# Between two indirect transfers of a graph network kernel, GpSimd's sequencer increments a semaphore in place of a write of one column of zeros

## The chip, the cores and the metric

The kernel runs on one core of one Trainium2 chip. The metric is the device time of one execution in microseconds (us). The engines are named as in the profile: PE is TensorE (PEld its weight load), DVE is VectorE, ACT is ScalarE, POOL is GpSimd, SP is SyncE. A name with a "q" behind it (POOLq, DVEq) is the engine's sequencer.

## The reference

Four layers of a graph network with the normalisation ahead of each, on N = 100000 nodes of 64 floats and E = 50000 edges whose destinations are sorted:

```python
h = jnp.maximum(_layernorm(x, axis=-1), 0.0)
x = x + _L0_gnn_ref(h, edge_weight, edge_index, 2)      # two hops of sum over edges of w * x[src]
h = jnp.maximum(_layernorm(x, axis=-1), 0.0)
x = x + _L1_gnn_ref(h, edge_index, L1_gnn_W, L1_gnn_b)  # (A + I) normalised by degrees, times W
h = jnp.maximum(_layernorm(x, axis=-1), 0.0)
x = x + _L2_gnn_ref(h, edge_index, L2_gnn_W1, ...)      # relu((h + sum of h[src]) W1.T + b1) W2.T + b2
h = jnp.maximum(_layernorm(x, axis=-1), 0.0)
x = x + _L3_gnn_ref(h, src, dst, edge_attr_32, ...)     # message MLP per edge, sum by destination, update MLP
```

Every layer gathers rows by source, does something to them, and sums them by destination.

## The kernel before

The edges stand in 128 partitions by 392 columns. A unit is 14 columns (`G`), that is 128 x 14 rows of 64 floats; a step takes two units (`b` = 0 and 1), and 14 steps (`STEPS`) make one pass over the edges. Rows are fetched by an index and stored by an index with indirect transfers that POOL issues, one per column: 128 rows each, and each raises a semaphore by 16 when it has landed. All five engines run programs of their own that are written out by hand and meet at semaphores only, so each engine works in the order in which its program stands.

By the trace the span has these stages:

- 24 to 105 us: 56 gathers for the first four units (lines 944 to 947).
- hop0, 140 to 1358: the first hop of layer 0. POOL issues two scatter-adds (line 963) and two gathers (`gather`, line 926) in turn.
- hop1, 1373 to 2131: the second hop, scatter-adds alone (line 1000). These are in a loop with registers; each wait on a register's value goes through `Settled.wait_ge` (lines 116 to 119), which puts a `sem_inc` of POOL's sequencer behind it (line 119).
- s0, 2136 to 3020, and s1, 3094 to 4000: the source sides of layers 1 and 2 (lines 1012 to 1040). In each step POOL issues a burst of 28 gathers by `gather_spaced` (line 1027), from `xu` in s0 and from `table` in s1. Beside them PE, ACT and DVE run two lanes of dense work for all nodes (`dense_add`, lines 2204 to 2221, takes PE's products on DVE; `source_add`, line 2240, takes those of the edges). In s0 a unit of `ga` is free when DVE has centred it (line 2251, waited for at line 1024), in s1 when DVE has added it (line 2227).
- t, 4000 to 5864: the destination side of layer 2 and all of layer 3. Per step POOL issues 28 scatters to the output (`t_scatter`, transfer on line 1057, waiting for the unit's result at line 1053) and 28 gathers (`t_gather`, line 1048), so that a burst is up to 56 transfers long. PE turns operands (line 1093), multiplies (line 1100 and 1104) and does the products by row and by pair (lines 1117 to 1133); ACT copies PSUM out (line 1496 and 1674); DVE takes the first product of a step at line 2455.

`gather_spaced` and `t_scatter` put an instruction between transfers: POOL writes `spacer`, a column of 128 zeros (lines 935 and 1056), and that write raises `s_slot`; ahead of the next write POOL waits until `s_slot` has the number of writes so far. Nobody reads `spacer`, and no other engine waits for `s_slot`. These two functions make 1232 and 392 such writes. The gathers of hop0 and the scatter-adds of both hops are issued without one.

Of the kernel before, what the change touches and what calls it, by code (L numbers as in the profile page):

```python
# [5 lines left out]
P = 128  # L6
# [8 lines left out]
G = 14  # L15
# [142 lines left out]
def gnn(nc, x, src, dst, edge_attr, edge_weight, W1g, b1g, W2a, b2a, W2b, b2b, mW1, mb1, mW2, mb2, uW1, ub1,  # L158
        uW2, ub2, out):
    ctx = ExitStack()  # L160
    with ctx:
        def sb(name, shape, dt=F32):
            return ctx.enter_context(nc.sbuf_tensor(name, shape, dt))

        def sem(name):
            return ctx.enter_context(nc.semaphore(name))
# [103 lines left out]
        isl, osl = (pair(n, [P, G], I32) for n in ("isl", "osl"))  # L270
        isl_of = [*isl, *pair("isl_ahead", [P, G], I32)]
        hsum = sb("hsum", [P, D])
        spacer = sb("spacer", [P, 1])
        fix = sb("fix", [P, 2 * D])
        brd = sb("brd", [P, 3 * D])
        bz = sb("bz", [P, 2 * P])
# [102 lines left out]

        s_asked = sem("prep_operands_ready")  # L380
        s_answer = sem("prep_products_in_psum")
        s_slot = sem("pool_spacer_written")
        s_turned = sem("keys_turned")
        s_krow = sem("key_rows_ready")
        s_kept = [sem(f"edge_nodes_stored{b}") for b in range(2)]
# [186 lines left out]
        def tcol(i, b):  # L572
            return (U - 1 - b) * G - 2 * G * i
# [287 lines left out]
        def _(pool):  # L861
            after = Settled(pool, s_passed)
# [61 lines left out]
            def gather(o, table, idx, s, columns=range(G)):  # L924
                for g in columns:
                    nc.gpsimd.indirect_dma_start(  # L926
                        o[:, g, :], None, table, bass.IndirectOffsetOnAxis(idx[:, g:g + 1], 0)).then_inc(s, 16)


            def gather_spaced(o, table, index, c, s, spaced):  # L930

                for g in range(G):
                    if spaced + g:
                        after.wait_ge(s_slot, spaced + g)
                    nc.gpsimd.memset(spacer[:, :], 0.0).then_inc(s_slot, 1)  # L935
                    gather(o, table, index[:, c:c + G], s, (g,))
                return spaced + G

            after.wait_ge(s_node, 1)
            spaced = 0  # L940
# [5 lines left out]
            for u in range(4):  # L946
                spaced = gather_spaced(ga_of[u], x, dstc_i, u * G, f.got[u], spaced)
# [63 lines left out]
            for k, f in enumerate(sp_):  # L1011
# [7 lines left out]
                def body(i, first, spaced):  # L1019
                    for b in B2K if k == 0 else B2K[::-1]:  # L1020
                        if not first:

                            if k == 0:
                                after.wait_ge(*f.centred.at(i - 1, ("l", b)))
                            else:
                                after.wait_ge(*f.ga_free.at(i - 1, ("g", b)))
                        spaced = gather_spaced(ga[b], table, index, ecol(i, b), f.got[b], spaced)
                    return spaced

                for i in range(STEPS):  # L1030
                    spaced = body(i, i == 0, spaced)
# [12 lines left out]
            def t_gather(i, spaced, first=False):  # L1044
                for b in B2K:
                    if not first:
                        after.wait_ge(*tt.ga_free.at(i - 1, ("g", b)))
                    spaced = gather_spaced(ga[b], tables[1], ptr_i, tcol(i, b), tt.got_a[b], spaced)
                return spaced

            def t_scatter(i, spaced):
                for b in B2K:
                    after.wait_ge(*tt.o_ready.at(i, ("o", b)))
                    for g in range(G):
                        after.wait_ge(s_slot, spaced + b * G + g)
                        nc.gpsimd.memset(spacer[:, :], 0.0).then_inc(s_slot, 1)  # L1056
                        nc.gpsimd.indirect_dma_start(  # L1057
                            out, bass.IndirectOffsetOnAxis(out_idx[:, tcol(i, b) + g:tcol(i, b) + g + 1], 0),
                            acc[b][:, g, :], None,
                            bounds_check=nodes_max, oob_is_err=False).then_inc(tt.written[b], 16)  # L1060
                return spaced + 2 * G
# [3 lines left out]
            spaced = t_gather(0, spaced, True)  # L1065
            spaced = t_gather(1, spaced)
            spaced = t_gather(2, spaced)
            spaced = t_scatter(0, spaced)
            spaced = t_gather(3, spaced)
            for i in range(2, STEPS - 2):  # L1070
                spaced = t_scatter(i - 1, spaced)
                spaced = t_gather(i + 2, spaced)
            for i in (STEPS - 3, STEPS - 2):
                spaced = t_scatter(i, spaced)
# [1635 lines left out]
```

## Time and profile before

| what | before |
|---|---|
| median of 3 runs | 5870.67 us (5870.47 to 5885.45) |
| the profiled execution | 5866.17 us |
| its span | 5864.4 us |
| mean granted clock of PE | 0.72 |
| PE busy | 3750.8 us (64%) |
| DVE busy | 3029.5 us (52%) |
| ACT busy | 2015.4 us (34%) |
| POOL busy | 3480.0 us (59%) |

Busy time is what an engine spent in instructions of its own; the writing of descriptors for an indirect transfer is counted as POOL's, the transfer itself is the DMA engines'. In the column of releasers, "issue" means that the engine waited for nothing that the profile shows, and "remote" that the wait ended at nothing recorded just before it on this core; the chain calls such a piece "another core or an unknown queue". The kernel has one core only.

### The profile page before, as it was taken

What the parts mean: (1) busy time and instruction counts of PE and PEld (TensorE: products, weight loads), DVE (VectorE), ACT (ScalarE), POOL (GpSimd) and SP (SyncE); (2) the same over time, 40 slices, a digit from 0 to 9 for tenths busy, and PEclk for the clock granted to TensorE, in tenths of its full rate; (3) what the DMA queues carried; (4) which work ended last, traced back from release to release, by engine and by line L of the source; (5) the groups of instructions that cost most, each with busy time, mean ns of one, the idle gap of its engine ahead of it and who ended that gap; (6) DMA issues with size and microseconds to landing.
All of it is one profiled execution on the core that took longest, in us unless ns stands there. A gap on an engine that the chain in (4) does not pass through costs nothing. (4 is left out here: it accounts for less than half of the span.)

```text
span 5864.4 us, 62199 instructions
## 1 busy us (share of the span) xinstructions
PE 3750.8 (64%) x18706; PEld 3003.9 (51%) x18706; DVE 3029.5 (52%) x7232; ACT 2015.4 (34%) x5132; POOL 3480.0 (59%) x4405
## 2 busy tenths in 40 slices
PE   3776666676999956556666666662566555666564
PEld 2544444446899954444455555552445444545453
DVE  4644444444656546566664666654454434554452
ACT  2454344441111114334444444431333323433242
POOL 5888888887888865544533544454445554445534
PEclk7776666765555557778788778876787777878786
DMA  8222223224444422222221333223121111221110
GB/s 287 50 51 51 51 51 61 43 38 80 84 86 86 86 30 87 81 89 82 88 95 55 109 123 111 102 98 135 57 85 55 59 56 54 72 71 55 59 54 17
DMA packets 335500, 452.20 MB, mean 77 GB/s; under 512 B 208111, under 2 KB 233301, under 8 KB 334740
## 3 DMA queue, kind: packets, MB, share of 16 engines
q1 hardware_dynamic: 159268, 361.69, 17.2%
q0 software_dynamic: 176000, 87.72, 11.4%
q8 instruction: 109, 1.79, 0.1%
q14 instruction: 123, 1.01, 0.1%
HBM read 258.41 MB, written 225.53 MB: 83 GB/s over the span
## 5 line engine op out<-in xcount | busy, mean ns | idle before, releaser
L926 POOL DMA_INDIRECT ga<-table,ptr_i x784 | 778.3, 993 | 150.0 <-issue 136.8
L1000 POOL DMA_INDIRECT xu<-acc,osl x392 | 626.9, 1599 | 142.8 <-issue 109.9
L935 POOL MEMSET spacer<- 128x1 f32 x1232 | 143.6, 117 | 889.3 <-DVE us L2227 409.1
L1205 PE MATMUL tp<-xw,cc 128*128 128x394 f32 x784 | 410.1, 622 | 329.4 <-DVE cc L2011 236.5
L1128 PE MATMUL mm<-bias,rows 128*128 128x455 bf16 x392 | 161.3, 411 | 608.1 <-ACT vt L1496 445.0
L1242 PE MATMUL tp<-us,wide 128*128 128x64 f32 x1568 | 416.8, 422 | 88.5 <-DVE us L2139 50.4
L1057 POOL DMA_INDIRECT out_x<-acc,out_idx x392 | 429.4, 1095 | 74.0 <-issue 69.8
L1205 PEld LDWEIGHTS tp<-xw,cc 128*128 128x128 f32 x784 | 139.9, 218 | 586.8 <-issue 303.7
L926 POOL DMA_INDIRECT ga<-xu,map_idx x392 | 394.1, 1005 | 77.4 <-issue 75.0
L1242 PEld LDWEIGHTS tp<-us,wide 128*128 128x128 f32 x1568 | 380.0, 332 | 93.2 <-DVE us L2139 50.6
L1255 PE MATMUL tp<-acc,wide 128*128 128x64 f32 x1560 | 423.3, 427 | 0.8
L1056 POOL MEMSET spacer<- 128x1 f32 x392 | 54.8, 140 | 617.2 <-DVEq L80 617.2
L1128 PEld LDWEIGHTS mm<-bias,rows 128*128 128x128 bf16 x392 | 56.5, 144 | 660.9 <-ACT vt L1496 450.8
L1255 PEld LDWEIGHTS tp<-acc,wide 128*128 128x128 f32 x1560 | 371.9, 329 | 20.8 <-ACT acc L1558 5.6
L963 POOL DMA_INDIRECT hop_even<-acc,osl x196 | 322.8, 1647 | 95.5 <-issue 57.3
L1190 PE MATMUL tp<-us,wide 128*128 128x64 f32 x1568 | 339.6, 420 | 58.6 <-DVE us L1928 58.6
L1190 PEld LDWEIGHTS tp<-us,wide 128*128 128x128 f32 x1568 | 335.2, 331 | 64.1 <-issue 64.0
L963 POOL DMA_INDIRECT hop_odd<-acc,osl x196 | 324.3, 1654 | 60.9 <-issue 57.9
L1558 ACT ACTIVATE acc<-tp,h 128x64 f32<-128x64 f32 x392 | 102.0, 311 | 692.7 <-PE tp L1255 538.7
L1100 PE MATMUL mm<-cc,u1s 128*128 128x512 f32 x448 | 242.3, 672 | 124.8 <-ACT cc L1585 54.7
L1496 ACT COPY vt<-tp 128x896 f32<-128x896 f32 x196 | 171.4, 905 | 410.1 <-remote 252.3
L1093 PE MATMUL mm<-ident,wide 128*128 128x128 f32 x1176 | 197.5, 322 | 171.0 <-DVE wide L2218 92.7
(376 smaller groups left out, 9771.6 us busy)
## 6 DMA issues: line engine op xcount, KB each, us to landing
wide<-xu SPq DMA_DIRECT2D x84, 448.0 KB
zx<-key_rows SPq DMA_DIRECT2D x28, 896.0 KB
out_x<-wide SPq DMA_DIRECT2D x56, 448.0 KB
table<-acc SPq DMA_DIRECT2D x56, 448.0 KB, 2.5
xf<-xs SPq DMA_DIRECT2D x56, 448.0 KB
wide<-table SPq DMA_DIRECT2D x56, 448.0 KB
xu<-in_x SPq DMA_DIRECT2D x25, 1000.0 KB
hop_even<-zeros SPq DMA_DIRECT2D x1, 12544.0 KB
```

The lines of the kernel that those rows point to most:

```text
L926: nc.gpsimd.indirect_dma_start(o[:, g, :], None, table, bass.IndirectOffsetOnAxis(idx[:, g:g + 1], 0)).then_inc(s, 16)
L963: nc.gpsimd.indirect_dma_start(hop[odd], bass.IndirectOffsetOnAxis(osl[b][:, g:g + 1], 0), acc[b][:, g, :], None, compute_op=ALU.add).then ...
L1000: nc.gpsimd.indirect_dma_start(xu, bass.IndirectOffsetOnAxis(osl[b][:, g:g + 1], 0), acc[b][:, g, :], None, compute_op=ALU.add).then_inc(f ...
L1057: nc.gpsimd.indirect_dma_start(out, bass.IndirectOffsetOnAxis(out_idx[:, tcol(i, b) + g:tcol(i, b) + g + 1], 0), acc[b][:, g, :], None, bo ...
L1093: t = nc.tensor.transpose(o[0:w, j * P:j * P + P], blk, ident[:, :])
L1100: t = nc.tensor.matmul(o[:, c:c + n], weights, flat(src_)[:, c:c + n], start=True, stop=extra is None)
L1128: nc.tensor.matmul(o[:, at:at + HB * C], rows3[:, :], bias[:, k, 0:HB * C], start=True, stop=False)
L1190: t = nc.tensor.matmul(o[:, g * D:g * D + D], equal[b][:, c, (g % 2) * P:(g % 2) * P + P], us[b][:, c, :], start=n == 0, stop=n == 1)
L1205: f.key_row.raise_by(nc.tensor.matmul(tp[1][:, at:at + KEYS], reach[:, g * P:g * P + P], key_steps, start=True, stop=True), ("g", b, g))
L1242: t = nc.tensor.matmul(o, equal_run[:, 2 * q + n, mine:mine + P], us[b][:, 2 * q + n, :], start=n == 0, stop=alone and n == 1)
L1255: t = nc.tensor.matmul(o, equal_run[:, c, 2 * P + mine:3 * P + mine], passed[:, c, :], start=False, stop=n == 1)
L1496: f.copied.raise_by(nc.scalar.copy(flat(vt[b]), tp[b][:, 0:W]), (n, b))
```

## The change

In both functions the wait for `s_slot` and the write of `spacer` give way to `pool.sem_inc(s_slot, 1)`, an instruction of POOL's sequencer. It stands where the write stood: ahead of each of the 1624 transfers. The waits for data that stood ahead of a unit's first write (lines 1024, 1026, 1047 and 1053) now stand ahead of its first increment. The tile `spacer` goes, and the semaphore has another name. No order of work changes on any engine.

```diff
--- before.py
+++ after.py
@@ -270,7 +270,6 @@
         isl, osl = (pair(n, [P, G], I32) for n in ("isl", "osl"))
         isl_of = [*isl, *pair("isl_ahead", [P, G], I32)]
         hsum = sb("hsum", [P, D])
-        spacer = sb("spacer", [P, 1])
         fix = sb("fix", [P, 2 * D])
         brd = sb("brd", [P, 3 * D])
         bz = sb("bz", [P, 2 * P])
@@ -379,7 +378,7 @@
 
         s_asked = sem("prep_operands_ready")
         s_answer = sem("prep_products_in_psum")
-        s_slot = sem("pool_spacer_written")
+        s_slot = sem("pool_transfers_spaced")
         s_turned = sem("keys_turned")
         s_krow = sem("key_rows_ready")
         s_kept = [sem(f"edge_nodes_stored{b}") for b in range(2)]
@@ -930,9 +929,7 @@
             def gather_spaced(o, table, index, c, s, spaced):
 
                 for g in range(G):
-                    if spaced + g:
-                        after.wait_ge(s_slot, spaced + g)
-                    nc.gpsimd.memset(spacer[:, :], 0.0).then_inc(s_slot, 1)
+                    pool.sem_inc(s_slot, 1)
                     gather(o, table, index[:, c:c + G], s, (g,))
                 return spaced + G
 
@@ -1052,8 +1049,7 @@
                 for b in B2K:
                     after.wait_ge(*tt.o_ready.at(i, ("o", b)))
                     for g in range(G):
-                        after.wait_ge(s_slot, spaced + b * G + g)
-                        nc.gpsimd.memset(spacer[:, :], 0.0).then_inc(s_slot, 1)
+                        pool.sem_inc(s_slot, 1)
                         nc.gpsimd.indirect_dma_start(
                             out, bass.IndirectOffsetOnAxis(out_idx[:, tcol(i, b) + g:tcol(i, b) + g + 1], 0),
                             acc[b][:, g, :], None,
```

## Rows read from the trace of the kernel before

**Rows 1.** Windows by stage: us of window, busy us of each engine (instructions), granted clock, DMA share, GB/s.

```profile
140.00:1260.00 1120.00, 765.09 (x2818) 510.57 (x2817) 517.83 (x1605) 491.97 (x1866) 913.01 (x680) 0.69 0.29 49
1373.00:2130.00 757.00, 702.54 (x3110) 677.88 (x3110) 442.18 (x1646) 101.44 (x390) 626.95 (x392) 0.50 0.45 79
2130.00:3020.00 890.00, 507.30 (x2599) 389.16 (x2599) 534.38 (x935) 351.33 (x735) 440.25 (x786) 0.77 0.24 82
4000.00:5864.00 1864.00, 1036.06 (x6219) 844.41 (x6218) 829.06 (x1708) 601.64 (x1102) 920.95 (x1616) 0.77 0.20 62
```

**Rows 2.** Chain that ended last, window 4000:5864: shares by line.

```profile
by line: another core or an unknown queue 35.3%; issue 12.3%; PE mm L1100 10.7%; PE mm L1131 5.1%; ACT vt L1496 4.9%; PE tp L1093 4.1%; PE mm L1119 3.1%; PE mm L1104 2.9%; DVE zx L1944 2.9%; ACT sq L1485 1.8%; PE mm L1128 1.6%; ACT zx L1501
```

**Rows 3.** Costliest groups of the page, the column writes: busy, mean ns | idle before, releaser.

```profile
L935 POOL MEMSET spacer<- 128x1 f32 x1232 | 143.6, 117 | 889.3 <-DVE us L2227 409.1
L1056 POOL MEMSET spacer<- 128x1 f32 x392 | 54.8, 140 | 617.2 <-DVEq L80 617.2
```

**Rows 4.** Waits, window 4000:5864: engine, line, releaser: us in total, times, longest.

```profile
DVE mean_row L2455 <- remote: 511.7, 13, 47.1
ACT xf L1674 <- remote: 354.5, 40, 29.0
POOL spacer L935 <- remote: 41.2, 40, 2.3
```

**Rows 5.** Timeline of PE, window 4677:4721: start, duration, instruction [idle before <-releaser].

```profile
4678.39 0.32 PE L1093 MATMUL tp<-ident,xw 128*128 128x128 f32 x1 [0.89 <-issue]
4720.22 0.56 PE L1128 MATMUL mm<-bias,rows 128*128 128x455 bf16 x1 [41.51 <-ACT vt L1496]
```

**Rows 6.** Timeline of ACT, window 4676:4721.

```profile
4704.55 0.53 ACT L1674 COPY xf<-mm 128x448 f32<-128x448 f32 x1 [24.19 <-remote]
4719.26 0.91 ACT L1496 COPY vt<-tp 128x896 f32<-128x896 f32 x1 [14.18 <-remote]
```

**Rows 7.** Waits of DVE, window 2130:4000.

```profile
DVE mean_row L2208 <- remote: 290.5, 15, 25.5
DVE xw L2240 <- remote: 122.1, 12, 17.0
DVE wide L2218 <- remote: 37.9, 10, 10.7
```

**Rows 8.** Timeline of POOL, window 2258:2330, the two ends of a burst.

```profile
2259.35 0.10 POOL L935 MEMSET spacer<- 128x1 f32 x1 [29.18 <-DVE xc L2251]
...
2295.25 0.95 POOL L926 DMA_INDIRECT ga<-xu,map_idx  x1 [0.19 <-issue]
2326.26 0.10 POOL L935 MEMSET spacer<- 128x1 f32 x1 [30.07 <-DVE xc L2251]
```

**Rows 9.** Timeline of DVE, window 2270:2330.

```profile
2272.02 1.09 DVE L2218 TENSOR_TENSOR wide<-wide,mm 128x896 f32<-128x896 f32 x1 [0.81 <-PE mm L1119]
...
2299.81 0.17 DVE L2208 SCALAR_TENSOR_TENSOR mean_row<-st,mm 128x14 f32<-128x14 f32 x1 [21.33 <-remote]
```

**Rows 10.** Waits of ACT, window 140:2130.

```profile
ACT acc L1558 <- PE tp L1255: 538.7, 166, 5.5
```

**Rows 11.** Timeline of POOL, transfers without a write between them, two windows.

```profile
338.88 1.02 POOL L926 DMA_INDIRECT ga<-in_x,isl  x1 [0.31 <-issue]
340.20 0.97 POOL L926 DMA_INDIRECT ga<-in_x,isl  x1 [0.30 <-issue]
...
1604.87 1.56 POOL L1000 DMA_INDIRECT xu<-acc,osl  x1 [0.30 <-issue]
```

**Rows 12.** Instructions of line 119: duration ns, smallest, median, largest; first and last start.

```profile
L119 POOLq EVENT_SEMAPHORE  x390: 17/17/17, 1422.6 to 2122.1; - x195
```

**Rows 13.** Timeline of POOL, window 3100:3104, transfers with a write between them.

```profile
3101.40 0.95 POOL L926 DMA_INDIRECT ga<-table,ptr_i  x1 [0.19 <-issue]
3102.35 0.11 POOL L935 MEMSET spacer<- 128x1 f32 x1
3102.65 0.95 POOL L926 DMA_INDIRECT ga<-table,ptr_i  x1 [0.19 <-issue]
```

## The prediction

> **What bounds the kernel now.** I read the windows by stage first. No engine is full over the span, and the stages differ [rows 1]: in hop0 and hop1 POOL is busy for 913.01 of 1120 us and 626.95 of 757 us, more than four fifths, and it sets the pace. In s0 the busiest engine is DVE with 534.38 of 890 us (60%), in t it is PE with 1036.06 of 1864 us (56%). So something other than an engine's work ends last there, and the change touches mainly these stages: all but 56 of its 1624 places lie in s0, s1 and t.
>
> The chain of waits says what it is. In t 35.3% of it, 658 us of 1864, has no owner on this core [rows 2]. POOL isn't it: in t it stood idle for 617.2 us ahead of the first column write of a burst of scatters, waiting for their data [rows 3]. The view of waits has the same piece from the other side [rows 4]: DVE waited 511.7 us in 13 pieces, about 39 us each, ahead of the first product of a step, and ACT 354.5 us ahead of its copies of messages, all "remote". What they wait for is PE's product. Look at one such place: PE finished its last turn at 4678.71 and then stood for 41.51 us, until ACT had copied [rows 5]; but ACT did its copies at 4704.55 and 4719.26, after "remote" waits of 24.19 and 14.18 us [rows 6], though PE had nothing left to do since 4678.71. PE had worked, and the news of it came up to 40 us late. Everybody then waits for everybody: PE for ACT, DVE for PE, POOL for the data.
>
> The same stands in s0 and s1, in smaller pieces [rows 7]: DVE waited 290.5 us in 15 pieces for products of the dense lanes and 122.1 us in 12 for those of the edges. One burst of POOL shows when. It runs from 2259.35 to 2296.20, 36.85 us, and then POOL is idle for 30.07 us until DVE has freed the buffers [rows 8]. DVE is served within 0.81 us of idleness at 2272.02, 12.7 us into the burst; its wait of 21.33 us begins at 2278.48, 19.1 us into it, and ends at 2299.81, 3.6 us after POOL's last gather [rows 9]. In hop0 and hop1, where POOL is busier than anywhere, there is no such wait: ACT's largest wait there is the ordinary one, for PE, 538.7 us in 166 pieces of at most 5.5 us [rows 10]. What hop0 and hop1 lack is the column write between transfers. Two differences go with it, which I can't part by this trace: their transfers come in pairs with waits for semaphores between the pairs, and a pair in hop1 has two increments of the sequencer ahead of it. So my reading is: **a long run of write, transfer, write, transfer on POOL holds up the news of PE's work.** How it does so the trace doesn't show.
>
> **The change part by part.** It takes out 1624 waits and 1624 writes on POOL and puts in 1624 increments of its sequencer.
>
> *The writes themselves.* They were busy for 143.6 and 54.8 us, 117 and 140 ns each [rows 3]. That isn't what the change gains. Two transfers without a write between them stand 0.30 us apart, in hop0 as in hop1 [rows 11]; an increment of the sequencer ahead of the pairs of hop1 took 17 ns and the distance is 0.30 us with it [rows 12]. With a write between them the distance is 0.30 us too: a gather ends at 3102.35, the write takes 0.11 and the next gather starts at 3102.65 [rows 13]. The write lies within a gap that is there anyway. From start to start a spaced gather takes 1.25 us, and one of hop0 0.97 + 0.30 = 1.27 us. So each transfer gains nothing or loses 0.02 us. In s0 and s1 POOL's burst is part of the loop: 784 x 0.02 = 16 us more. In t POOL has 617.2 us of idleness to take it in, so nothing. The bounds of this term: 0, if the gap isn't longer by anything, and 1624 x 0.08 = 130 us, if each transfer takes the longer of hop0's two, 1.02 + 0.31 = 1.33 us [rows 11], and all of it shows. I take 16.
>
> *The news of PE's work in t.* At most the 658 us of the chain go, at least nothing. When they go, other things come last: POOL's 56 transfers a step, 56 x 1.27 = 71 us, and PE's work, 1036.06 / 14 = 74 us of 133 us, both with ordinary waits around them. I take two thirds: 439 us. It leaves 1864 - 439 = 1425 us, 102 us a step, of which PE would be busy for 73%; hop0, where POOL is the bound, has 82%, and t's round from POOL through DVE, PE and ACT back to POOL is longer.
>
> *The same in s0 and s1.* At most DVE's three waits go, 290.5 + 122.1 + 37.9 = 450 us [rows 7]; at least nothing. The loop here also has POOL's burst in it, of which 30 us a step run without DVE, and PE's real work falls due in the same time. I take half: 225 us.
>
> *Other parts.* 41.2 us of POOL's own waits, 40 times "remote" ahead of a write in t [rows 4], go with the wait for `s_slot`; POOL is idle there for longer, so I count nothing. The 56 first gathers lie ahead of hop0 and lose 56 x 0.02 = 1 us: nothing. The tile's 128 x 1 floats cost nothing in either direction. Hop0 and hop1 don't change.
>
> The sum goes against the profiled execution's 5866.17 us, which stands 0.08% below the median of the runs, 5870.67: 5866 - 439 - 225 + 16 = **5218 us**. If both terms went whole it would be 5866 - 658 - 450 = 4758 us.
>
> **The rivals.** *A, the news is late for another reason,* such as the transfers alone, their length of run, or PE itself. Then only the distance changes: 5866 + 16 = **5882 us**, no difference that a measurement of this kernel can tell (about 0.3%, 18 us). For it: a write of 117 ns in every 1.25 us is little to hold up an engine for 20 us, and the runs in s0 and t are longer than in the hops. Against it: POOL's share of busy time in the hops is far higher, with no late piece. The Trainium skill speaks for A ("TensorE: Matmul & The Clock Gate", section "The cost: per-tile semaphore tail"): each increment at the end of a matmul is one write of a register, and these follow each other at about 26.3 ns apiece. By that rule PE's news would be out in well under a microsecond whatever POOL does, the waits would be something else, and the time would be A's 5882 us. The 24.19 us behind an idle PE [rows 6] do not look like that.
>
> *B, the increment is no spacer.* A sequencer can run ahead of its engine: then it issues all 28 increments and transfers of a burst without a stop, while the wait for the former write kept it within one transfer of the engine. If what holds up PE's news is a run of transfers queued on POOL, the hold begins at the burst's start and not, as now, between 12.7 and 19.1 us into it [rows 9]. Each of the 27 bursts of s0 and s1 after the first would hold DVE for 12.7 us more: 343 us, and 5866 + 343 + 16 = **6225 us**. The point that decides is whether DVE still gets a product in a burst's first 12.7 us. For it: this is the one thing that the wait for `s_slot` does. Against it: in hop1 the sequencer's increments stood among transfers and nothing was late. The Trainium skill bears on this rival ("Perfetto Trace Analysis", section "DMA Instruction — SWDGE (GPSIMD)"): the sequencer is ready for the next instruction once it has pushed the transfer into the wait queue. By that, the increments may be executed before the transfers ahead of them and would space nothing, as B has it; a sequencer's instruction of 17 ns among transfers [rows 12] is as far as the trace agrees.
>
> **How the numbers follow.** My forecast has 0.52, A 0.28, B 0.20. The forecast is faster by far more than 0.3% in all its range. A is split: 0.17 within 0.3%, 0.05 faster (a part of POOL's own waits and of a few late pieces goes), 0.06 slower (the 0.08 us a transfer shows in part). B is slower. So faster 0.57, same 0.17, slower 0.26. The range goes from 4800, where both terms go almost whole (4758), to 6000, which takes in A with its dearer gap (5866 + 130 = 5996) and leaves B out. The forecast's own range is 4800 to 5650, at the upper end with a third of its gain (5866 - 221 = 5645).
>
> **What would show it.** In the profile after, right: no group on lines 935 and 1056; POOL's transfers still 0.30 us apart; the "remote" waits of DVE at lines 2455 and 2208 and of ACT at line 1674 reduced to ordinary ones that name PE; the chain's part without owner in t well under 10%; POOL's idleness ahead of the scatters shorter. A is right if these waits stay at about 500 and 290 us. B is right if DVE's waits in s0 begin at the start of a burst and their sum grows by some 340 us. The prediction is wrong if the waits go and the stages don't get shorter: then what came next, PE's or POOL's round, was just as long.

## The result

| | before | after |
|---|---|---|
| median, 26 runs each | 5859.45 us (5840.28 to 5885.68) | 5898.86 us (5870.43 to 5938.95) |
| ratio, 95% interval | 1 | 1.0061 [1.0045, 1.0077] |
| the profiled execution, its span | 5866.17, 5864.4 us | 5921.96, 5919.7 us |
| granted clock of PE | 0.72 | 0.716 |

The changed kernel is 0.6% slower: a small loss where a gain of 11% was forecast. It is spread over three stages. The windows of the kernel before, cut where POOL's first gather of s0, s1 and t begins (columns as in [rows 1]):

```profile
2136.60:3093.80 957.20, 560.19 (x2901) 429.26 (x2901) 594.67 (x1044) 393.68 (x823) 441.18 (x787) 0.78 0.24 82
3093.80:4075.10 981.30, 601.15 (x3360) 482.99 (x3361) 583.21 (x991) 380.82 (x778) 452.54 (x788) 0.77 0.30 106
4075.10:5864.40 1789.30, 1023.48 (x6141) 833.08 (x6139) 782.28 (x1615) 592.27 (x1088) 894.08 (x1569) 0.77 0.19 59
```

and the same stages of the kernel after:

```profile
2135.90:3111.70 975.80, 564.24 (x2903) 430.53 (x2904) 594.77 (x1047) 393.14 (x823) 402.38 (x395) 0.77 0.24 81
3111.70:4103.80 992.10, 594.72 (x3362) 476.75 (x3361) 582.65 (x988) 380.51 (x777) 398.93 (x396) 0.77 0.30 105
4103.80:5919.70 1815.90, 1012.85 (x6139) 824.86 (x6137) 782.76 (x1614) 591.92 (x1088) 800.19 (x786) 0.76 0.19 58
```

They are 18.6, 10.8 and 26.6 us longer, together 56 us for the 55 us between the two spans. POOL has less work in them (the writes are gone), everybody else the same, and the stages are longer all the same: idleness grew. The page's groups of POOL show it, beside [rows 3]:

```profile
L925 POOL DMA_INDIRECT ga<-table,ptr_i x784 | 768.2, 980 | 712.1 <-DVE us L2223 425.0
L1053 POOL DMA_INDIRECT out_x<-acc,out_idx x392 | 424.7, 1083 | 815.6 <-DVEq L80 695.3
```

The wait for the scatters' data, which now stands ahead of the scatters themselves, is 695.3 us in place of 617.2. The timeline of POOL in a burst:

```profile
2264.38 0.94 POOL L925 DMA_INDIRECT ga<-xu,map_idx  x1 [0.30 <-issue]
2265.63 0.94 POOL L925 DMA_INDIRECT ga<-xu,map_idx  x1 [0.31 <-issue]
```

Transfers stand 0.30 us apart without the write, as they did with it [rows 13]: 1.25 us from start to start, before and after. The news of PE is as late as it was. ACT's "remote" waits from 2130 us on come to 1162 us, after 1021 (sums over its rows). The waits in t (window 4000:5919), beside [rows 4], first DVE's, then ACT's:

```profile
DVE mean_row L2451 <- PE mm L1129: 425.4, 22, 45.8
...
DVE mean_row L2451 <- remote: 132.1, 3, 49.8
```

```profile
ACT xf L1670 <- remote: 364.4, 39, 34.6
```

Of DVE's 425.4 us the profile now names PE as the releaser. One such place shows what that means: PE's timeline, then ACT's, then DVE's (window 4717:4772).

```profile
4717.83 1.70 PE L1089 MATMUL tp<-ident,xw 128*128 128x128 f32 x14
4766.50 0.56 PE L1124 MATMUL mm<-bias,rows 128*128 128x455 bf16 x1 [46.97 <-ACT vt L1492]
...
4770.16 0.53 PE L1129 MATMUL mm<-wg,vt 128*128 128x65 f32 x2
```

```profile
4750.84 0.53 ACT L1670 COPY xf<-mm 128x448 f32<-128x448 f32 x1 [30.45 <-remote]
4765.54 1.71 ACT L1492 COPY vt<-tp 128x896 f32<-128x896 f32 x2 [14.17 <-remote]
```

```profile
4770.72 0.17 DVE L2451 SCALAR_TENSOR_TENSOR mean_row<-st,mm 128x14 f32<-128x14 f32 x1 [45.76 <-PE mm L1129]
```

PE's last turn ended at 4719.53, and ACT's copy of it began at 4765.54, 46.0 us later: that is the late news. PE stood idle for that copy; then it made DVE's product, which ended at 4770.69, and DVE began 0.03 us later. So DVE's wait of 45.76 us is no late news in itself, it is for a PE that ACT had held up. Most of the 511.7 us of [rows 4] is of this kind too: in those 13 waits DVE starts 115.5 us in all behind the end of PE's last product. In the kernel before, at the place of [rows 5], the product ended at 4724.19 and DVE's wait of 41.62 us 2.4 us later:

```profile
4723.86 0.33 PE L1133 MATMUL mm<-wg,vt 128*128 128x65 f32 x2
```

```profile
4726.55 0.17 DVE L2455 SCALAR_TENSOR_TENSOR mean_row<-st,mm 128x14 f32<-128x14 f32 x1 [41.62 <-remote]
```

The chain's part without owner in t stands at 36.6%, after 35.3% [rows 2]:

```profile
by line: another core or an unknown queue 36.6%; PE mm L1096 11.1%; issue 9.2%; PE mm L1127 6.2%; ACT vt L1492 4.7%; PE tp L1089 4.0%; PE mm L1115 3.4%; PE mm L1100 3.4%; DVE zx L1940 2.8%; PE mm L1124 1.9%; ACT zx L1497 1.8%; PE mm L1129 1
```

### The profile page after: what moved, and what is told of

Read it like the earlier page. It is cut to its first block and busy times, and to the rows that moved or that the text cites. A ratio compares the mean times of both kernels' runs of the same rounds, so it can differ in the third digit from the quotient of the medians.

```text
span 5919.7 us, 62089 instructions
## 1 busy us (share of the span) xinstructions
PE 3736.5 (63%) x18706; PEld 2992.1 (51%) x18706; DVE 3028.5 (51%) x7232; ACT 2012.6 (34%) x5132; POOL 3290.8 (56%) x2781
## 5 line engine op out<-in xcount | busy, mean ns | idle before, releaser
L1053 POOL DMA_INDIRECT out_x<-acc,out_idx x392 | 424.7, 1083 | 815.6 <-DVEq L80 695.3
L1581 ACT COPY cc<-mm 128x896 f32<-128x896 f32 x168 | 151.1, 901 | 461.7 <-remote 252.0
L1089 PEld LDWEIGHTS mm<-ident,wide 128*128 128x128 f32 x1176 | 171.4, 175 | 261.1 <-issue 191.0
```

What stands on the lines that cost most here:

```text
L1053: nc.gpsimd.indirect_dma_start(out, bass.IndirectOffsetOnAxis(out_idx[:, tcol(i, b) + g:tcol(i, b) + g + 1], 0), acc[b][:, g, :], None, bo ...
L1089: t = nc.tensor.transpose(o[0:w, j * P:j * P + P], blk, ident[:, :])
```

## The experiments

The kernel before took between 5771 and 5883 us (medians) on the chips that the experiments ran on, so each is given as a ratio to the kernel before on its own chip. "Distance" is from the start of one transfer of a burst to the start of the next, the usual one of the gathers; the scatters of t stand some 0.04 us further apart. The letters L, R and P in the expectations are theories of what holds up PE's news: L the length of an uninterrupted run of transfers, R their rate, P something in PE's own program.

| kernel | ahead of each transfer | distance, us | ratio to before |
|---|---|---|---|
| before | 1 write, wait, increment by the write | 1.25 | 1 |
| after | 1 increment | 1.25 | 1.0061 [1.0045, 1.0077] |
| e1_bare | nothing | 1.25 | 0.992 [0.9895, 0.9946] |
| e5_inc2 | 2 increments | 1.25 | 1.0325 [1.0294, 1.0357] |
| e15_write_inc2 | 2 increments, 1 write | 1.25 | 1.0381 [1.0354, 1.0409] |
| e10_lag | 1 write, wait for the 14th before | 1.25 | 1.0009 [0.9981, 1.0037] |
| e9_oneinc3 | 3 writes, 1 wait | 1.27 | 0.9985 [0.9966, 1.0004] |
| e6_run14 | nothing; each 14 wait for landing | 1.25, a stop per 14 | 0.9201 [0.9146, 0.9256] |
| e2_run4 | nothing; each 4 wait for landing | 1.25, a stop per 4 | 0.9069 [0.9041, 0.9097] |
| e7_writes2 | 2 writes, 2 waits | 1.36 | 0.8877 [0.8836, 0.8918] |
| e11_alternate | 2 and 3 in turn | 1.36, 1.52 | 0.8429 [0.8402, 0.8455] |
| e8_writes3 | 3 writes, 3 waits | 1.52 | 0.853 [0.8498, 0.8561] |
| e13_inc_first | 2 increments, 3 writes | 1.52 | 0.8531 [0.8515, 0.8547] |
| e14_mix | 3 in s0 and s1, 2 and 3 in t | 1.52; 1.36, 1.52 | 0.8443 [0.8424, 0.8462] |
| e3_writes4 | 4 writes, 4 waits | 1.68 | 0.8726 [0.8699, 0.8752] |
| e12_writes3_inc2 | 3 writes, 2 increments behind | 2.08 | 1.0006 [0.9991, 1.0021] |

### Does the increment space anything? (e1_bare)

```diff
-                    pool.sem_inc(s_slot, 1)
                     gather(o, table, index[:, c:c + G], s, (g,))
```

and the same in `t_scatter`.

> Neither write nor increment between transfers. Theory 1 (the increment spaces nothing: it runs ahead on the sequencer): the same as the changed kernel, 0.6% above the kernel before, some 5895 us, and the same late news of PE (DVE's waits of 100 us and more at its first products, remote). Theory 2 (an increment does space a little): slower than the changed kernel, above 5950 us.

Measured: 5829.85 us, 0.992 [0.9895, 0.9946], so 0.8% *faster* than the kernel before and 1.4% faster than the changed one. Both theories missed: the increment doesn't space, and it isn't free; without it the kernel gets better. The late news stays: ACT's "remote" waits from 2130 us on are 772 us, less than the 1021 of the kernel before but far from none, and DVE's wait at its first product in t is 517.2 us.

### Is it the run, the rate, or PE? (e2_run4, e3_writes4, e4_few)

e2_run4, from the bare kernel, in both functions:

```diff
+            sent, last = {}, []
+
+            def apart(s, g):
+                if g % 4 == 0 and last:
+                    after.wait_ge(*last[-1])
+                sent[id(s)] = sent.get(id(s), 0) + 16
+                last.append((s, sent[id(s)]))
...
+                    apart(s, g)
                     gather(o, table, index[:, c:c + G], s, (g,))
```

> Neither write nor increment; before each 4th transfer of a unit POOL waits until the transfers so far have landed. Theory L (the length of an uninterrupted run is what holds up PE's news): the remote waits of DVE and ACT go as in hop0, chain piece without owner in the last stage from 36% to under 10%, time 5000 to 5400 us although each wait for a landing costs POOL some 2 us. Theory R (the rate of transfers does it): the waits shrink with the mean rate, by a third to a half, 5500 to 5750 us. Theory P (PE's own program does it, not POOL): 5850 to 6000 us.

Measured: 5327.92 us, 0.9069 [0.9041, 0.9097], in theory L's range and below R's. DVE and ACT have 2.9 us of remote waits left from 2130 us on, where the kernel before has 2024.6 (the sum over their rows). What bounds it now is what was put in; of POOL's waits from 2130 us on:

```profile
POOL ga L924 <- DMA ga<-table,ptr_i: 451.5, 208, 6.2
...
POOL ga L924 <- DMA ga<-xu,map_idx: 247.7, 109, 4.5
POOL out_x L1060 <- DMA out_x<-acc,out_idx: 230.4, 98, 5.9
```

e3_writes4, from the kernel before (in `t_scatter` likewise):

```diff
-                    if spaced + g:
-                        after.wait_ge(s_slot, spaced + g)
-                    nc.gpsimd.memset(spacer[:, :], 0.0).then_inc(s_slot, 1)
+                    for w in range(4):
+                        if spaced + g + w:
+                            after.wait_ge(s_slot, 4 * (spaced + g) + w)
+                        nc.gpsimd.memset(spacer[:, :], 0.0).then_inc(s_slot, 1)
```

> Four writes of the column between two transfers, each waiting for the one before it, so that transfers stand some 1.0 us apart in place of 0.30 us and a burst of 28 takes some 55 us in place of 36. Theory R (rate): PE's news is prompt, remote waits of DVE under 100 us in all, and the time falls below 5700 us though the bursts are longer. Theory L (length of run): the news is late for the whole longer burst, 6200 us or more. Theory P: 5870 to 6100 us.

Measured: 5131.68 us, 0.8726 [0.8699, 0.8752]: POOL does four times the writes, each burst is a third longer, and the kernel is 13% faster. Theory R said this; L and P are out, L because these bursts aren't interrupted at all. That e2 had come out in L's range is no contradiction: its stops make the mean distance as great as four writes do and greater (below), and what R was given there was sized too low. e4_few agrees from the other side: with `for g in range(2)` for the 14 of a unit, and the counts that are waited for made to fit, it leaves out 12 of the 14 transfers of a unit and with them rows of the result; no wait in it ends remote.

> Only 2 of the 14 transfers of each unit are issued in the source sides and in the last stage (gathers and scatters); the other rows stay what they were. Theories L and R: no remote waits, 4500 to 5100 us. Theory P: remote waits stay, 5600 us or more.

Measured: 4523.18 us, one run. As work runs there on rows that were not fetched, it is no more than a rough floor for what these stages take beside their transfers.

### Where does it turn? (e6_run14, e7_writes2, e8_writes3, e11_alternate)

e6_run14 is e2_run4 with `g % 14`; e7 and e8 are e3 with two and three writes; e11 has `for w in range(2 + g % 2)`.

> As the kernel that waits for landings before each 4th transfer, but before each 14th: runs of 14 at full rate (17.5 us), one stop of some 2 us between. Theory R (the mean rate decides): 1.25 + 1.75/14 = 1.38 us a transfer, nearly the full rate, so the news stays late in most bursts, 5600 us or more. If instead a run shorter than some length is free whatever its rate: near the 5330 us of runs of 4.

> Two writes of the column, each waiting for the one before it: some 0.15 us more between transfers, 1.40 us from start to start. Theory R with a gradual effect: between one write (5870) and four (5130), about 5550 us. Theory R with a sharp point: either near 5870 (still overloaded) or, already free, about 5000 us, since POOL's bursts are shorter than with four writes.

> Three writes: some 1.53 us from start to start. If the news of PE is prompt here too, POOL's bursts are shorter than with four writes by 0.14 us x 1568 = 220 us in the stages concerned, of which most shows since POOL is the bound there: 4950 to 5050 us. If the news is late again: 5200 to 5600 us.

> Two and three writes in turn: some 1.44 us from start to start in the mean. Two writes gave 0.888 of the kernel before with late news, three 0.853 without. If the point from which PE's news is prompt lies below 1.44 us: 0.83 to 0.85, as POOL is the bound with three writes. If above: between 0.855 and 0.888.

Measured: 5323.42, 5130.76, 4924.69 and 4944.2 us (ratios above, the last on another chip). Timelines of POOL in s1, with two writes:

```profile
3001.28 0.94 POOL L926 DMA_INDIRECT ga<-table,ptr_i  x1
3002.21 0.27 POOL L936 MEMSET spacer<- 128x1 f32 x2
3002.64 1.30 POOL L926 DMA_INDIRECT ga<-table,ptr_i  x1
```

and with three:

```profile
3002.88 0.95 POOL L926 DMA_INDIRECT ga<-table,ptr_i  x1
3003.82 0.43 POOL L936 MEMSET spacer<- 128x1 f32 x3
3004.40 1.75 POOL L926 DMA_INDIRECT ga<-table,ptr_i  x1
```

The distance is 1.36 us in the one and 1.52 in the other. The remote waits of DVE and ACT from 2130 us on come to 649 us at 1.36, 305 us with 1.36 and 1.52 in turn, and to nothing at 1.52; to 981 us in runs of 14 at 1.25 with a stop, and to 2.9 us in runs of 4. The stops were longer than the 1.75 us that the expectation of e6 counts with (in e6 the transfers on both sides of one start at 3022.76 and 3027.80 us). So here is the mean distance as the traces have it, over all transfers of s0, s1 and t that start less than 8 us apart, slow ones and stops included:

| kernel | mean distance, us | remote waits of DVE and ACT, us |
|---|---|---|
| before | 1.36 | 2025 |
| e9_oneinc3 (below) | 1.43 | 1911 |
| e6_run14 | 1.47 | 981 |
| e7_writes2 | 1.50 | 649 |
| e11_alternate | 1.61 | 305 |
| e8_writes3 | 1.67 | 0 |
| e3_writes4 | 1.80 | 0 |
| e2_run4 | 1.91 | 2.9 |

So the mean distance decides, roughly, whether it is made by writes or by stops. e6's time came out where theory R had not put it (5600 us or more), near that of runs of 4 (0.920 for 0.907), but for another reason: half of the late waits are left and the stops are fewer. e7 was expected at 5550 or at the ends; at 5131 us it gained more than a straight line between one write and four gives. In e8's view of waits DVE's largest are now ordinary ones, which end with the work that they name:

```profile
DVE acc L2426 <- PE mm L1121: 153.7, 20, 24.0
DVE st L2410 <- ACT sq L1487: 90.8, 52, 7.1
DVE us L2229 <- DMA ga<-table,ptr_i: 57.4, 12, 14.8
```

and its stages, cut as above, are 708, 742 and 1358 us for 957, 981 and 1789:

```profile
2123.90:2832.00 708.10, 507.71 (x2902) 390.35 (x2903) 594.88 (x1046) 392.62 (x823) 532.90 (x1571) 0.89 0.36 111
2832.00:3574.00 742.00, 551.25 (x3361) 451.33 (x3362) 579.26 (x989) 380.85 (x777) 558.11 (x1572) 0.86 0.42 140
3574.00:4931.50 1357.50, 989.11 (x6140) 788.39 (x6138) 785.89 (x1614) 589.82 (x1088) 1077.43 (x3135) 0.85 0.26 78
```

With the waits gone PE is also granted more clock, 0.89 for 0.78 in s0, and its 2900 or so matmuls there take 508 us for 560, which may be part of the gain. The chain of e8 from 2100 us on says what is late next: POOL, with 34.0 + 14.3 + 10.4 + 4.5 = 63%.

```profile
by line: POOL ga L926 34.0%; POOL out_x L1059 14.3%; issue 13.9%; POOL spacer L936 10.4%; POOL spacer L1058 4.5%; PE mm L1102 3.3%; PE mm L1121 1.9%; PE mm L1133 1.3%; DVE acc L1946 1.1%; ACT zx L1595 0.8%; PE mm L1095 0.6%; DMA ga<-xu,map_
```

That is why four writes are slower than three: POOL is most of the chain, and of 0.16 us more for each of 1568 transfers, 251 us, 113 us show (0.8726 less 0.853, of 5777 us).

### Is it the writes, or the distance? (e9_oneinc3)

```diff
+                    nc.gpsimd.memset(spacer[:, 0:1], 0.0)
+                    nc.gpsimd.memset(spacer[:, 1:2], 0.0)
+                    nc.gpsimd.memset(spacer[:, 2:3], 0.0).then_inc(s_slot, 1)
-                    nc.gpsimd.memset(spacer[:, :], 0.0).then_inc(s_slot, 1)
```

> Three writes ahead of each transfer, to three columns, with one wait and one increment in all, not three. If the time that POOL's engine is taken up between transfers is what relieves PE: with some 1.5 us from start to start no late news of PE, as with three waits and increments, 4900 to 4960 us (0.853 of the kernel before). If the writes run closer together and the distance is under 1.4 us: late news, 5100 to 5500 us. If the waits and increments of the three matter by themselves: away from the 0.853 at the same distance.

Measured: 5861.89 us, 0.9985 [0.9966, 1.0004]. The timeline of POOL:

```profile
3100.49 0.95 POOL L926 DMA_INDIRECT ga<-table,ptr_i  x1 [0.15 <-issue]
3101.43 0.12 POOL L935 MEMSET spacer<- 128x1 f32 x1
3101.46 0.12 POOL L936 MEMSET spacer<- 128x1 f32 x1
3101.49 0.12 POOL L937 MEMSET spacer<- 128x1 f32 x1
3101.76 0.94 POOL L926 DMA_INDIRECT ga<-table,ptr_i  x1 [0.15 <-issue]
```

Three writes without waits follow each other 0.03 us apart and fit into the gap that is there anyway; the distance is 1.27 us, and the time is that of one write. So a write neither holds up PE's news nor helps it: it is the waits between writes that make the distance, and the distance that counts. The size of the loss at this distance was taken too low in the expectation (5100 to 5500).

### What does an increment cost? (e5_inc2, e10_lag, e12_writes3_inc2, e13_inc_first, e15_write_inc2)

e5_inc2 is the changed kernel with the line `pool.sem_inc(s_slot, 1)` twice.

> Two increments of the sequencer ahead of each transfer in place of one. Bare transfers measured 0.992 of the kernel before, one increment 1.006. If an increment by itself adds to what holds up PE's news: slower again by a like step, 5950 us or more (1.015 to 1.02). If the difference between bare and one increment came from something else (where the waits for data stand): 5880 to 5910 us as with one.

Measured: 5965.57 us, 1.0325 [1.0294, 1.0357]: bare, one, two go 0.992, 1.006, 1.033. There were two readings: the increments themselves, or the sequencer that issues increments and transfers ahead of its engine once the wait for the write is gone (rival B). e10_lag lets the sequencer run ahead with the write in place:

```diff
-                    if spaced + g:
-                        after.wait_ge(s_slot, spaced + g)
-                    nc.gpsimd.memset(spacer[:, :], 0.0).then_inc(s_slot, 1)
+                    if spaced + g >= G:
+                        after.wait_ge(s_slot, spaced + g - G + 1)
+                    nc.gpsimd.memset(spacer[:, g:g + 1], 0.0).then_inc(s_slot, 1)
```

> One write and one increment a transfer as in the kernel before, but each wait is for the write 14 transfers earlier, so that POOL's sequencer can run ahead. If the sequencer running ahead (rival B of the prediction) is what makes one increment slower than one write: slower than the kernel before, by 0.5% to 1.5%. If it plays no part: 0.995 to 1.005.

Measured: 5866.22 us, 1.0009 [0.9981, 1.0037]. Running ahead costs nothing that shows. e15_write_inc2 then has two increments ahead of the write, at the close distance and with the wait that keeps the sequencer near:

```diff
+                    pool.sem_inc(s_more, 1)
+                    pool.sem_inc(s_more, 1)
                     if spaced + g:
                         after.wait_ge(s_slot, spaced + g)
```

> The kernel before, one write with its wait ahead of each transfer, and two increments of the sequencer ahead of the write, so that the distance stays 1.25 us and the wait keeps the sequencer near its engine. If increments cost time wherever transfers stand this close: 1.02 to 1.04 of the kernel before (two increments against none gave 1.033/0.992 = 1.041). If what costs is that the sequencer issues increments and transfers in a rush ahead of its engine: 0.995 to 1.01.

Measured: 6105.3 us, 1.0381 [1.0354, 1.0409], with the distance unchanged; POOL in s1:

```profile
3201.24 0.94 POOL L927 DMA_INDIRECT ga<-table,ptr_i  x1 [0.19 <-issue]
3202.17 0.12 POOL L938 MEMSET spacer<- 128x1 f32 x1
3202.49 0.95 POOL L927 DMA_INDIRECT ga<-table,ptr_i  x1 [0.19 <-issue]
```

So it is the increments: some 1.9% each at this distance, without any rush. Whether they cost anything at 1.52 us was asked next. The first try, e12, put two between the last of three writes and the transfer:

> Three writes ahead of each transfer, which alone gave 0.853 of the kernel before with no late news in the source sides, and two increments of the sequencer besides. If an increment takes from the same limited thing as the transfers and PE's news: late news comes back, 0.87 to 0.95. If increments only cost where the transfers stand 0.30 us apart, or where the sequencer issues them in a rush ahead of its engine: 0.85 to 0.86, unchanged.

Measured: 5780.28 us, 1.0006 [0.9991, 1.0021]. Neither side of the expectation: the whole gain was gone, and yet no wait of DVE or ACT ended remote. The timeline says why:

```profile
3100.99 0.94 POOL L927 DMA_INDIRECT ga<-table,ptr_i  x1 [0.72 <-issue]
3101.93 0.42 POOL L937 MEMSET spacer<- 128x1 f32 x3
3103.07 0.94 POOL L927 DMA_INDIRECT ga<-table,ptr_i  x1 [0.72 <-issue]
```

The transfer starts 0.72 us behind the writes in place of 0.15, the distance is 2.08 us, and POOL alone sets the time: 1568 transfers by 0.56 us are some 880 us, about what was lost (5780 for 4925). It told nothing of the increments, so e13 puts them ahead of the writes, where the former transfer hides them (the edit of e15, on three writes):

> Three writes and two increments a transfer, but the increments stand ahead of the writes, where the sequencer has time for them, so that transfers stand 1.52 us from start to start as without increments (0.853 of the kernel before). With the increments behind the writes the distance was 2.09 us, the news prompt and POOL itself the bound, which tells nothing of the increments. If an increment takes from the same limited thing as the transfers and PE's news: late news in the source sides (none without increments), 0.87 to 0.95. If not: no late news, 0.85 to 0.86.

Measured: 4920.57 us, 0.8531 [0.8515, 0.8547], where e8 has 0.853; no remote waits of DVE or ACT: at 1.52 us the increments cost nothing. POOL in s1 again stands 1.52 us apart:

```profile
3000.60 0.95 POOL L927 DMA_INDIRECT ga<-table,ptr_i  x1
3001.55 0.43 POOL L939 MEMSET spacer<- 128x1 f32 x3
3002.12 0.95 POOL L927 DMA_INDIRECT ga<-table,ptr_i  x1
```

### A version that beats both (e14_mix)

Three writes in s0 and s1, two and three in turn in t:

```diff
-                    for w in range(2 + g % 2):
+                    for w in range(2 + (by or g) % 2):
...
-                        spaced = gather_spaced(ga[b], table, index, ecol(i, b), f.got[b], spaced)
+                        spaced = gather_spaced(ga[b], table, index, ecol(i, b), f.got[b], spaced, 1)
```

> Three writes ahead of each transfer of the source sides, two and three in turn in the last stage, where POOL is the bound with three. Alone they gave 0.853 and 0.843, in runs on different chips. If some late news in the source sides cost the second of them anything: 0.83 to 0.84; else 0.84 to 0.85.

Measured: 4871.25 us, 0.8443 [0.8424, 0.8462] of the kernel before (5770.79 us on that chip): 15.6% faster. On ratios it is level with e11 (0.8429), so the late news that e11 has left in s0 and s1, 60 us of its 305, cost nothing that can be told. In t both have the same pattern of writes, and e11 has 245 us of remote waits there, e14, on another chip, 25: between 1.36 and 1.52 us the amount of late news varies.

## Why the prediction was wrong

**The step that failed** is the one in bold type there: that a long run of write, transfer, write, transfer holds up the news of PE's work. The runs showed in its place that the transfers alone do it, when they stand 1.25 us apart from start to start: taking the writes away changes the time by 0.8% (e1) and adding two more at nearly the same distance by nothing that can be told (e9), with the late news still there in both, and adding distance removes it (e8). The prediction saw the late news and the stages that it is in, and set its price at 439 + 225 = 664 us for taking it away; of that nothing came, as the late news stayed. e8 took it away and needs 0.853 of the time: 852 us less than 5777 on its chip; by the traces, of two chips, the three stages are 957 + 981 + 1789 - 708 - 742 - 1358 = 919 us shorter. Of these t has 432 us, near the term of 439. s0 and s1 have 488, more than twice the 225 that was taken and more than the 450 that was called the most: the late waits there are not DVE's three alone but 859 us over all rows of DVE and ACT, and PE's clock rose. So t's term was about right and that of s0 and s1 too low; both were credited to an edit that doesn't act on them. One reading under them was wrong as well: DVE's 511.7 us were taken for late news, while most of that is a wait for PE held up by ACT, to which the news is late (shown above).

**Where the trace of before would have told.** The prediction compared hop0 and hop1 with s0 and t by POOL's busy share, found the hops busier, and so cleared the transfers. The same rows hold the number that counts: 1120 us for 680 transfers is 1.65 us from start to start in hop0, 757 us for 392 is 1.93 us in hop1 [rows 1], and 1.25 us in a burst [rows 13]. A scatter-add of 1.6 us fills POOL and spaces the transfers at once. The rate has to be taken while a burst runs: over the whole of s0, pauses included, 392 transfers in 957 us are fewer than hop0's. The prediction named two differences besides the write, "which I can't part by this trace", and then weighed only the write; the distance was neither of them.

**Rival A** (0.28) had the cause, "the transfers alone", as one of three that it named, and nearly the time: 5882 us forecast, 5898.86 measured. That it came so near is partly luck: 16 us were for a greater distance, which measured no different (1.25 and 1.25 us), and the loss is the increment's own cost, 1.4% against bare transfers, less the 0.8% by which the write with its increment had been worse than nothing. What the prediction said against A, the hops' busy share, is what misled it. The Trainium skill ("TensorE: Matmul & The Clock Gate", section "The cost: per-tile semaphore tail") stood beside A with a tail of some 26.3 ns an increment, by which PE's news wouldn't be late by tens of microseconds. The time came out as by that rule, but the trace disagrees with the reason: at 1.25 us the news is 46.0 us late at the place shown above, and at 1.52 us the same matmuls with the same increments leave no "remote" wait.

**Rival B** (0.20) was right in that the increments space nothing and run ahead, and wrong in that this matters. The view by line shows the running ahead:

```profile
L932 POOLq EVENT_SEMAPHORE  x1231: 17/17/43, 25.5 to 5632.1; - x176
```

The last increment ahead of a gather was made at 5632.1 us, the last gather started at 5647.36: by 1.25 us a transfer the sequencer was 12 transfers ahead. This is as the Trainium skill has it ("Perfetto Trace Analysis", section "DMA Instruction — SWDGE (GPSIMD)": the sequencer takes the next instruction once the transfer is in the wait queue), and the trace agrees. But e10 lets the sequencer run ahead too, and measured 1.0009 [0.9981, 1.0037]; the 343 us that B set for it didn't come.

**The other terms.** The distance: 0.02 us more was forecast, none measured. The writes' 143.6 and 54.8 us of busy time were rightly costed at nothing. The increment's 17 ns were costed at nothing as well, and that is the second miss: at 1.25 us one costs 1.4% to 2.6% of the kernel (e1, after, e5), some 80 to 150 us for 1624 of them, 50 to 90 ns each.

**What stays open.** Why it is PE's news that waits for POOL's transfers, and what it is that transfers and increments both take from. In the kernel before, every "remote" wait of DVE and ACT from 2130 us on is for PE; beside them POOL waited late for its own writes, 41.2 us in 40 pieces of at most 2.3 us [rows 4]. Full DMA engines are not the reason there: while ACT waited at the place of [rows 6], they were 9% busy and PE did nothing (columns as in [rows 1]):

```profile
4700.00:4720.00 20.00, 0.00 (x0) 0.00 (x0) 0.00 (x0) 1.27 (x2) 14.03 (x28) 0.50 0.09 21
```

The runs show a limit between 1.36 us, where some news is late, and 1.52 us, where none is, that increments make it worse below and not above, and that the writes on POOL's engine play no part in themselves (e9). They show no mechanism. Whether fewer rows a transfer would move the limit wasn't tried.

## What to carry to other kernels

When waits end late at an engine that had long finished, compare the stages that have them with those that don't by every rate that can be read, starts per microsecond within a burst as well as busy share; the stage whose engine looks busiest may be the one whose transfers stand furthest apart. Before a spacer is made cheaper, ask what it spaces: here three waits for a write per transfer, which make POOL slower by 0.27 us a transfer, are worth 15% of the kernel, because POOL had 30 to 44 us a step to spare [rows 3, 8]. Stop spacing at the point where the late waits are gone, for from there more distance only costs: here 113 us for the fourth write, and in e12 some 860 us for 0.56 us a transfer.

## What was not expected of the hardware

- Indirect transfers of 128 rows that start every 1.25 us make semaphore news of PE late by 46.0 us at one place of the changed kernel and by 40.6 us at one of the kernel before [rows 5, 6], and at 1.52 us no such wait is left. The DMA engines are 19% to 30% busy in these stages.
- An increment by POOL's sequencer, 17 ns in the trace, costs the whole kernel 1.4% to 2.6% for 1624 of them in such a stream, and nothing at 1.52 us.
- Two increments between the last of three writes and the transfer behind it put the transfer's start from 0.15 to 0.72 us behind the write: 0.57 us for the two, where the trace has 17 ns for one. Placed ahead of the writes, at 1.52 us, they cost nothing.
- Three writes of a column without waits start 0.03 us apart; with a wait between them each takes some 0.15 us (0.43 us for three).
